# Turning tile 0 first, the weights in the attention tails, and storing a row ahead of two loads

**Profiler page.** The page is one execution under the profiler, slowest core; times in us unless marked ns, Lnnn a source line. Parts: engine busy times, 40 slices in busy tenths (PEclk is TensorE's granted clock), DMA queues, the critical chain, the costliest instruction groups (busy, mean ns, idle before and its releaser), DMA issues.

```text
span 671.7 us, 16718 instructions; the slowest of 8 cores (662.5 to 671.7 us)
## 1 busy us (share of the span) xinstructions
PE 586.2 (87%) x7273; PEld 335.1 (50%) x7273; DVE 437.8 (65%) x690; ACT 364.5 (54%) x521; POOL 193.0 (29%) x134
## 2 busy tenths in 40 slices
PE   0368888989989999999867789899999999999993
PEld 0246845675544445444334574847554445444441
DVE  3669572535799999585486674546479999821333
ACT  0677251212458887839537553122228898776553
POOL 1482023222135664203022102332213765310000
PEclk9987999989999999999889799899989999999997
DMA  8800100004375545332551040001255652002333
GB/s 271 297 5 2 34 34 2 2 3 127 75 181 143 147 120 173 120 125 63 188 191 60 28 164 2 3 1 40 89 142 148 174 162 64 21 34 93 126 125 125
DMA packets 28410, 65.56 MB, mean 98 GB/s; under 512 B 5898, under 2 KB 14130, under 8 KB 26930
## 3 DMA queue, kind: packets, MB, share of 16 engines
q1 hardware_dynamic: 27760, 64.35, 31.0%
q10 hardware_dynamic: 578, 0.15, 0.1%
HBM read 35.82 MB, written 17.83 MB: 80 GB/s over the span
## 4 chain that ended last, share of the span: by engine, by line
PE 68%; DVE 15%; DMA 7%; ACT 5%; issue 3%; POOL 1%; SPq 0%; DVEq 0%; ACTq 0%
PE banks L1414 18%; PE banks L1441 17%; PE banks L1274 10%; PE banks L1307 7%; PE banks L1314 4%; DMA pix<-L_conv_pw_w 3%; DVE feat L1046 3%; PE banks L1420 2%; PE banks L1290 2%; PE banks L1375 2%; DMA y<-feat 2%; PE banks L1376 2%; DVE bn_s L802 1%; DVE feat L839 1%; DVE stage L833 1%
## 5 line engine op out<-in xcount | busy, mean ns | idle before, releaser
L1441 PE MATMUL banks<-pix,w 128*128 128x512 f16 x768 | 172.9, 386 | 0.2
L1414 PE MATMUL banks<-pad,diag 64*64 64x512 f16 x648 | 147.1, 380 | 1.7 <-DMA att<-pad 1.7
L1416 PE MATMUL banks<-att,diag 64*64 64x512 f16 x648 | 147.2, 380 | 0.0
L1418 PE MATMUL banks<-att,diag 64*64 64x512 f16 x648 | 147.1, 380 | 0.0
L1420 PE MATMUL banks<-pad,diag 64*64 64x512 f16 x648 | 147.1, 380 | 0.0
L1441 PEld LDWEIGHTS banks<-pix,w 128*128 128x128 f16 x768 | 75.9, 100 | 92.5 <-issue 7.9
L1414 PEld LDWEIGHTS banks<-pad,diag 64*64 64x64 f16 x648 | 67.2, 107 | 65.6 <-issue 13.8
L541 POOL TENSOR_TENSOR pix<-work,pix 128x1024 f16<-128x1024 f32 x32 | 68.3, 2136 | 86.8 <-ACT pix L650 86.8
L1018 DVE SCALAR_TENSOR_TENSOR banks<-feat,small,banks 128x1024 f32<-128x1024 f32 (+1 forms) x72 | 91.3, 1271 | 2.5 <-PE banks L1420 1.1
L660 ACT ACTIVATE att<-banks,c,i 128x512 f32<-128x512 f32 x64 | 49.1, 776 | 54.0 <-PE banks L1441 37.2
L1420 PEld LDWEIGHTS banks<-pad,diag 64*64 64x64 f16 x648 | 67.2, 107 | 6.7
(11 more groups left out here) (217 smaller groups left out, 1043.7 us busy)
## 6 DMA issues: line engine op xcount, KB each, us to landing
stage<-x SPq DMA_DIRECT2D x32, 512.0 KB, 4.9
y<-feat SPq DMA_DIRECT2D x64, 256.0 KB, 2.8
att<-pad SPq DMA_DIRECT2D x128, 82.5 KB, 2.3
pad<-x SPq DMA_DIRECT2D x3, 2048.0 KB, 10.4
stage<-x SPq DMA_DIRECT2D x2, 2048.0 KB, 10.2
stage<-x SPq DMA_DIRECT2D x2, 1024.0 KB, 8.3
att<-x SPq DMA_DIRECT2D x1, 2048.0 KB, 19.7
feat<-x SPq DMA_DIRECT2D x1, 2048.0 KB, 25.6
```

The costliest lines, as they stand in the source:

```text
L1414: mm(out[1][0:H], diag[0:H, t % 2, ws, i, 0, :], img16[0:H, xs, r + HR:r + ROWS, dx:dx + WW], start=first, stop=end)
L1416: mm(out[1][H:P], diag[0:H, t % 2, ws, i, 1, :], swap[0:H, k_sw, xs, dy:dy + HR, dx:dx + WW], start=first, stop=end)
L1418: mm(out[0][0:H], diag[H:P, t % 2, ws, i, 1, :], swap[H:P, k_sw, xs, dy:dy + HR, dx:dx + WW], start=first, stop=end)
L1441: ins = mm(pw_ps[n], w16[:, t, ws, u * P:(u + 1) * P], hid[:, j, t, hs, :], start=(t == 0 and ws + hs == 0), stop=(t == T - 1 and ws == 1))
```

**Starting point.**

| | before |
|---|---|
| median of three runs | 673.92 us (672.47 to 674.32) |
| the profiled execution's own time | 673.43 us |
| its span (slowest core) | 671.7 us |
| TensorE busy | 586.2 us (87%) |
| VectorE busy | 437.8 us (65%) |
| ScalarE busy | 364.5 us (54%) |
| GpSimd busy | 193.0 us (29%) |
| TensorE's share of the chain that ended last | 68% |
| mean granted TensorE clock of this core | 0.966 |
| TensorE from 50 to 60 us | busy 8.38 of 10 us at a granted clock of 0.55 |

**Task.**

```python
# layer 0: x = x + attention(_gn(x), bases)      f is (b, 512, 4096), bases (512, 64)
b = _l2norm(bases, axis=1)
for _ in range(3):
    attention = softmax(einsum('bcn,bck->bnk', f, b), axis=2)
    attention_normed = _l1norm(attention, axis=1)
    b = _l2norm(einsum('bcn,bnk->bck', f, attention_normed), axis=1)
feats_recon = einsum('bck,bnk->bcn', b, attention)
# layer 1: x = x + conv(_gn(x))
h = relu(bn1(depthwise3x3(x) + dw_b));  h = prune(h, 4.0)
h = relu(bn2(pointwise(h, pw_w) + pw_b));  h = prune(h, 0.001)
```

**Change tried.** In the first image all eight blocks of tile 0 are turned ahead of tile 1's (the second image keeps the alternating order), the logits of tile 0 come right behind the first three blocks and those of tile 1 ahead of block 7. The bases are normalised ahead of tile 1's statistics. The weights are fetched into `pad` when tile 1 has been split, and turned two tiles at a time in the tails of attention stages 0 and 1, unscaled; the scale is applied by the two evictions. Three sets of filler matmuls are gone (16, 12, and in the first image the 8 in each of two tails). For the second image, the loads of tiles 2 and 3 are both queued behind the store of output row 1 (before: tile 2 behind row 0, tile 3 behind row 1), tile 1 is split ahead of tile 2's statistics, tile 3's statistics come ahead of `finish(b, 2)`, and the points at which ScalarE and TensorE do their parts are moved to fit.

```diff
-    BLOCKS = [(i % 2, i // 2) for i in range(NT // 2)] + [(t, i) for t in (2, 3) for i in range(NT // 4)]
+    LATE = [(t, i) for t in (2, 3) for i in range(NT // 4)]
+    BLOCKS = [[(t, i) for t in (0, 1) for i in range(NT // 4)] + LATE] + [[(i % 2, i // 2) for i in range(NT // 2)] + LATE] * (B - 1)
@@ SyncE
+                if b == 0:
+                    sp.wait_ge(wlo_ok, T)
+                    sp.dma_start(w_dram, w16[:].rearrange("p t s c -> p (t s c)")).then_inc(w_saved, 16)
...
-                    if not last and u < 2:
-                        load_x(b + 1, u + 2)
+                    if not last and u == 1:
+                        load_x(b + 1, 2)
+                        load_x(b + 1, 3)
...
+            sp.wait_ge(a_lop, 2)
             sp.dma_start(pw_raw.rearrange("p (u c) -> p u c", u=T),
@@ GpSimd, second image
-                    for t in range(1, T):
-                        pow_a(b + 1, t)
-                        lo_a(b + 1, t - 1)
-                    lo_a(b + 1, T - 1)
+                    pow_a(b + 1, 1)
+                    lo_a(b + 1, 0)
+                    lo_a(b + 1, 1)
+                    pow_a(b + 1, 2)
+                    pow_a(b + 1, 3)
+                    lo_a(b + 1, 2)
+                    lo_a(b + 1, 3)
@@ ScalarE
+                        if b == 0:
+                            for t in range(2 * s, 2 * s + 2):
+                                act.wait_ge(wt_ok, t + 1)
+                                act.activation(w16[:, t, 0, :], banks[:, 4 + t % 2, :], ACT.Identity,
+                                               scale=PW_SCALE).then_inc(whi_ok, 1)
...
-                        for k, at in enumerate(((1, 2), (1, 3), (2, 4), (2, 5), (3, 4), (3, 4), (3, 6), (3, 6))):
+                        for k, at in enumerate(((1, 3), (1, 4), (2, 1), (2, 2), (3, 2), (3, 3), (3, 5), (3, 5))):
                             if not last and (u, j) == at:
                                 hi_a(b + 1, k // 2, k % 2, b)
@@ VectorE, second image
                     low_a(nb, 0)
                     finish(b, 1)
+                    low_a(nb, 1)
                     stats_a(nb, 2)
                     spread_a(nb, 2)
-                    low_a(nb, 1)
                     scale_a(nb, 2)
+                    stats_a(nb, 3)
                     finish(b, 2)
                     take_block(nb, 0)
                     take_block(nb, 1)
-                    stats_a(nb, 3)
+                    spread_a(nb, 3)
                     take_block(nb, 3)
+                    scale_a(nb, 3)
                     take_block(nb, 5)
-                    spread_a(nb, 3)
                     low_a(nb, 2)
-                    scale_a(nb, 3)
@@ TensorE
+            def turn_weights(s):
+                pe.wait_ge(w_in, 16)
+                if s > 0:
+                    pe.wait_ge(wlo_ok, 2 * s)
+                for t in range(2 * s, 2 * s + 2):
+                    for u in range(T):
+                        ins = mm(banks[:, 4 + t % 2, u * P:(u + 1) * P], pw_raw[:, u * C + t * P:u * C + (t + 1) * P],
+                                 ident[:], start=True, stop=True)
+                    ins.then_inc(wt_ok, 1)
...
-                    if s < STAGES - 1:
+                    if s < STAGES - 1 and b == 0:
+                        turn_weights(s)
+                    elif s < STAGES - 1:
                         keep_warm(WARM_NORM, 0)
...
-                        for t, at in enumerate(((0, 5), (1, 2), (2, 6), (3, 4))):
+                        for t, at in enumerate(((0, 5), (1, 2), (2, 6), (3, 0))):
                             if (u, j) == at:
                                 stat_a(b + 1, t)
-                        for t, at in enumerate(((0, 6), (1, 4), (2, 7), (3, 5))):
+                        for t, at in enumerate(((0, 6), (1, 4), (2, 7), (3, 2))):
...
-            stat_a(0, 1)
-            spread_a(0, 1)
-            pe.wait_ge(w_in, 16)
-            for t in range(T):
-                for u in range(T):
-                    ins = mm(banks[:, t, u * P:(u + 1) * P], pw_raw[:, u * C + t * P:u * C + (t + 1) * P], scaled,
-                             start=True, stop=True)
-                ins.then_inc(setup_t, 1)
...
-            keep_warm(WARM_LOW, 4)
...
+            pe.wait_ge(a_lop, 1)
             for e in range(3):
                 turn_block(0, e)
+            for g in range(NG):
+                logits(b0_hl, g, [0])
+            stat_a(0, T - 1)
+            spread_a(0, T - 1)
             for e in range(3, EARLY):
+                if e == 7:
+                    pe.wait_ge(a_lop, 2)
+                    for g in range(NG):
+                        logits(b0_hl, g, [1])
                 turn_block(0, e)
-                if e == 5:
-                    pe.wait_ge(setup_v, SETUP_W)
-                    keep_warm(WARM_BASES, 0)
-                    pe.wait_ge(setup_v, SETUP_B0)
-                if e >= 8:
-                    logits(b0_hl, (e - 8) % NG, [(e - 8) // NG])
```

More of the change, by code:

```diff
@@ L34 @@
 SWAP_SLOTS = 3
-WARM_LOW = 16
-WARM_BASES = 12
 WARM_SOFTMAX = 7
@@ L190, in conv_preact_block @@
         setup32 = pix[:].bitcast(F32)
-        onesf, scaled, prm_rows = (work[:, 3, 0:P], setup32[:, T * C + P:T * C + 2 * P],
-                                   setup32[0:10 * T, T * C + 2 * P:T * C + 3 * P])
-        pw_raw = setup32[:, 0:T * C]
+        onesf, prm_rows = (work[:, 3, 0:P],
+                           setup32[0:10 * T, T * C + 2 * P:T * C + 3 * P])
+        pw_raw = pad[:, 0:T * C]
         small = sb("small", [P, 192], F32)
@@ L272, in conv_preact_block @@
         setup_v = sem("setup_v", 1)
-        setup_a = sem("setup_a", 1)
+        wt_ok = sem("wt_ok", 1)
+        whi_ok = sem("whi_ok", 1)
+        wlo_ok = sem("wlo_ok", 1)
         setup_t = sem("setup_t", 1)
@@ L377, in conv_preact_block, with place_T @@
         FIRST_V = 2
[L379 to L385, removed]
+        SETUP_D, SETUP_B0 = 8, 11
+        def place_T(b, e):
+            t, i = BLOCKS[b][e]
             return featT[:, 4 * i:4 * i + 4, :, t * P:(t + 1) * P]
@@ L457, in _ @@
             sp.dma_start(staged(0, 2), xv[0, 2]).then_inc(x_in[2], 16)
+            sp.dma_start(taps[:], dw_w.rearrange("(t p) o h w -> p t (o h w)", p=P)).then_inc(taps_in, 16)
+            sp.dma_start(staged(0, T - 1), xv[0, T - 1]).then_inc(x_in[T - 1], 16)
+            sp.wait_ge(a_lop, 2)
             sp.dma_start(pw_raw.rearrange("p (u c) -> p u c", u=T),
                          pw_w.rearrange("(u p) c h w -> p u (c h w)", p=P)).then_inc(w_in, 16)
-            sp.dma_start(taps[:], dw_w.rearrange("(t p) o h w -> p t (o h w)", p=P)).then_inc(taps_in, 16)
-            sp.dma_start(staged(0, T - 1), xv[0, T - 1]).then_inc(x_in[T - 1], 16)
             sp.wait_ge(taps_ok, 3)
@@ L465, in _ @@
             sp.dma_start(taps_hl[H:P, :, :, 1, :], taps_hl[0:H, :, :, 0, :]).then_inc(tsw_in, 16)
-            sp.wait_ge(setup_v, SETUP_W)
-            sp.dma_start(w_dram, w16[:].rearrange("p t s c -> p (t s c)")).then_inc(w_saved, 16)
             for b in range(B):
@@ L523, in body @@
                         diagonals(s)
-                    if s == 0:
+                    if s == 1:
                         pool.wait_ge(a_lov, nth(a_lov, b, T))
+                        pool.wait_ge(wt_ok, T)
                         pool.memset(flat16[:, :, 0:PW + 1], 0.0)
@@ L547, in body @@
                     pow_a(b + 1, 0)
-                    for t in range(1, T):
-                        pow_a(b + 1, t)
-                        lo_a(b + 1, t - 1)
-                    lo_a(b + 1, T - 1)
+                    pow_a(b + 1, 1)
[5 more added lines that the diff above has]
+                    lo_a(b + 1, 3)
             pool.wait_ge(filled, 1)
             pool.affine_select(out=ident[:], in_=ident[:], compare_op=ALU.not_equal, fill=1.0, base=0,
-                               pattern=[[-1, P]], channel_multiplier=1)
-            pool.affine_select(out=scaled, in_=scaled, compare_op=ALU.not_equal, fill=PW_SCALE, base=0,
                                pattern=[[-1, P]], channel_multiplier=1)
@@ L574, in _ @@
             pow_a(0, 0)
-            pool.wait_ge(setup_v, 3)
+            pool.wait_ge(setup_v, 5)
+            pool.tensor_tensor(b0_norm, b0_norm, half_c[0:K], ALU.pow).then_inc(setup_p, 1)
             pool.tensor_tensor(prm[:, V1, :], prm[:, V1, :], mhalf_c.to_broadcast([P, T]), ALU.pow)
@@ L580, in _ @@
             pow_a(0, 2)
-            pool.wait_ge(setup_v, 5)
-            pool.tensor_tensor(b0_norm, b0_norm, half_c[0:K], ALU.pow).then_inc(setup_p, 1)
             lo_a(0, 1)
@@ L678, in take_block @@
                 act.wait_ge(trx_ok, nth(trx_ok, b, e + 1))
-                act.activation(place_T(e),
+                act.activation(place_T(b, e),
                                tr_ps[e % 3].rearrange("p (i s c) -> p i s c", s=2, c=P),
@@ L778, in _ @@
                     if t == T - 1:
-                        take_block(0, early[h])
```

(76 more changed lines are left out.)

**After the run.** New time over old: 0.9961, so close to no change.

The changed kernel took 671.13 us (median of 18 runs) against 674.03 us for the kernel before in as many. The ratio is 0.9961, with a 95% interval from 0.995 to 0.9973. So the change gains 0.4%, 2.6 us by the ratio, and not the 8 us forecast; the time itself lies just inside the stated range. Ratios here leave out executions in which one die ran at a visibly lower clock.

A forecast was written before the change was run, and what follows sets the result against it. TensorE, busy 87% of the span, was taken as the bound, with the change acting on two stretches where it is not. 6 - 1.5 - 0.5 + 4 = 8 us, so 673.9 - 8 = 666 us, range 660 to 671.5.

The forecast's parts named there:

- The start: First image's preparation: 6 us gained from weights moved away and tile 3 ready earlier, less 1.5 us for a lower clock.
- tile 2's statistics were to lose 2.4 us of waiting: First image's start: with the weights gone, tile 2's statistics wait about 2.4 us less.
- Tile 3 was to be ready 3 us earlier: First image's start: less waiting and no weight evictions on VectorE make tile 3 ready some 3 us earlier.
- The logits of tiles 0 and 1: First image's start: about five of eight logit groups stood behind tile 3's low half; now none, another 3 us gained.
- The clock was to cost 1.5 us: Before the first image's attention: fillers are gone, TensorE idles more and runs at a lower clock, 1.5 us lost.
- The tails: Two attention tails: turning the weights there replaces fillers and a wait, nearly free; extra evictions may add 0.5 us.
- The boundary: Between the images: earlier store, split and tile 3 load, against later tile 2 load and row 2 finish; net 4 us gained.
- Row 1's store: Boundary: it took 9.80 us with tile 2's load ahead; alone it should take some 3 to 4 us.
- The finish of row 2: Boundary: its 5.39 us of work start some 3 us later, which holds ScalarE's results of row 3.
- TensorE's 9.3 us of waits for evicted blocks: Boundary: these waits, 9.3 us in all, should mostly go.
- Tile 3's x: Boundary: the second image's tile 3 input arrives about 10 us earlier.
- longer stops of TensorE at the boundary: Rival: stops some 8 us beyond freed waits, low clock eats the start's gain, 677 us; slower by over 0.3%: chance 0.07.

**Why the prediction was right in direction and wrong in size.**

The prediction said 666 us (660 to 671.5), 8 us faster. Measured were 671.13 us, inside the range, and a gain of 2.6 us by the ratio, a third of what was forecast.

**The main cause** of the small gain is the change's part at the boundary between the images. It was to gain 4 us, and it costs 3.0 us when put alone into the kernel before (ratio 1.0044). The first image's part alone gained 5.5 us (ratio 0.9919). The largest single cost found in the boundary part is the load of tile 2 of the second image, queued behind the store of output row 1. With nothing but that load order added to the first image's part, the ratio was 1.0021: 1.0% lost, about 7 us, though on another chip. The other edits give much of that back. With ScalarE's split of tiles 0 and 1 and GpSimd's order moved as well, the ratio on that same chip was 0.9941. And in the whole change, load still late, putting two of TensorE's steps for tile 2 back to back gave 0.9925, nearly what the first image's part has alone. So the late load is not a fixed price: what it costs depends on the orders behind it.

**The start: sum right, terms not.** Forecast were 6 us less 1.5 for a lower clock, and 0.5 off for the tails, so 4 us. The first update came 4.0 us earlier on the median core. That the sum fits is in part luck:

- With the weights gone, tile 2's statistics were to lose 2.4 us of waiting. That gave nothing: from the start of tile 2's statistics to the start of tile 3's it took 9.6 us before and 9.7 us after. A small VectorE instruction behind tile 2's statistics now took 1.56 us in place of 0.16 and ended with GpSimd's low half of tile 0 (39.88 and 39.86 us).
- Normalising the bases ahead of tile 1's statistics had no term. It pushed these back by 2.0 us, and the statistics behind them too.
- Tile 3 was to be ready 3 us earlier. VectorE's low half of it ended 1.4 us earlier on the median core, and GpSimd's share of it, now the later of the two, later than before (67.5 against 62.39 us on the slowest cores).
- The logits of tiles 0 and 1, done ahead of that point, were to give 3 us. The gain came from here, as far as the chain of waits shows; no run took it apart.
- The clock was to cost 1.5 us, since fillers are gone. In the chain, 96 logit matmuls took 4.80 us at a granted clock of 0.55, against 2.80 us at the full clock. But with the fillers TensorE had worked at half the clock as well: 10.4 us up to the first update, against 9.0 us after, as far as the profiles record the clock. What the fillers had been worth was not tried, so this term stays open.

**The tails: about right.** They were to cost 0.5 us. From the first to the last update of the first image it took 72.3 us before, and as long in the kernel with the boundary part alone (medians of the cores). With the weights turned there it was 73.0 us in the change and 73.7 us with the first image's part alone. On single cores it is near 72.3 or near 73.8 us in both kinds of kernel, so the cost is small and not sharply measured.

**The boundary: the step that failed.** The prediction netted it at 4 us gained; it lost 3.9 us on the median core (88.8 to 92.8 us from the finish of row 1 to the second image's first update). Its terms, in times counted from the finish of row 1 on the median core unless said otherwise:

- Row 1's store was to take 3 to 4 us. Its last piece took 7.15 us on the slowest core with nothing of x ahead of it: its own seven pieces were in front, and tile 2's load beside it. Tile 1 was to be split 6 us earlier; VectorE's low half of it ended 2.1 us earlier (20.4 against 22.5 us).
- Tile 2's x was to come 5 us later. It landed 9.0 us later (17.9 against 8.9), and with tile 1's low half ahead of them its statistics started 11.4 us later (20.4 against 8.9).
- The finish of row 2 was to start 3 us later. It started 11.7 us later (40.5 against 28.8). This is the most mis-sized term, and nearly all of it is the late start of tile 2's statistics: from there to the finish of row 2 it took 19.9 us before and 20.1 us after. What stands in between has changed, though, and it is now one thing after the other: TensorE's matmul, a chunk of 12 pointwise matmuls at half clock (5.14 us), the spread, the scaling (2.41 us) and tile 3's statistics (4.8 us). With the chunk taken out from between the statistics and the spread, the finish came 3.0 us earlier and the ratio fell to 0.9925.
- TensorE's 9.3 us of waits for evicted blocks were to go, and did (0.2 us on the slowest core). But it then stood 12.8 us at the statistics of tiles 2 and 3 and 4.9 us for results of row 3, so that all its waits came to 20.7 us, against 19.6 before.
- A lower clock at the boundary had no term. TensorE's busy time at half the clock went from 11.0 to 14.4 us there, in a stretch in which it idled only 1.6 us more. By estimate that is 1.7 of the 3.9 us.
- Tile 3's x was to arrive 10 us earlier. It landed 9.1 us earlier (337.9 against 347.0 us from the core's start), 4.7 us of which the core had already gained when it got to the finish of row 1, and that bought nothing that could be measured: with tile 3's statistics, scaling and halves back at their old places the ratio was 0.9973 against 0.9961, with overlapping intervals.

The forecast named longer stops of TensorE at the boundary as the strongest way to the other side, 8 us net. The boundary did turn into a loss, at about half that size; the start's gain outweighed it.

What helped at the boundary was the earlier split of tile 1 on ScalarE, with the points of tile 0 and GpSimd's order moved along: against the late load alone, on the same chip, the stretch fell from 93.2 to 89.9 us and the ratio from 1.0021 to 0.9941. Which of these edits did it was not taken apart. They were not tried with tile 2's load in its old place; that they would gain there is open.

One thing is read from a single profile of each kernel: before, the cores arrived at the boundary's loads at different times (tile 2's x from 317.0 to 323.1 us, after from 321.8 to 325.5). The spans spread over 9.2 us before and 4.6 us after. That would be a part of why the slowest core gained and the median did not; it was not tested by itself.

**What to carry to other kernels.**

When a store and a load share a queue, putting one first puts the other last. Ask which of the two the next in-order stop of the busiest engine hangs on; here it was the load: 8.5 us of lateness alone cost about 7 us, and much of it came back when the orders of other engines were moved too. When several steps are moved, walk the new chain from its first wait to its last and add it up; a wait that disappears is worth nothing if the engine then stands at another, as happened at the start and at the boundary. And where one engine does two small steps of a chain, put nothing long between them: with a chunk of 12 matmuls between statistics and spread the kernel was about 0.4% slower.

**What the runs showed of the hardware.**

GpSimd's part of tile 1's low half took 3.09 us in the kernel before, when VectorE's part had ended, and 5.74 us after, when both began together. VectorE's timeline of the slowest core after:

```profile
325.67 2.83 DVE L846 TENSOR_TENSOR feat<-pad,feat 128x2560 f16<-128x2560 f32 x1 [12.42 <-ACT feat L610]
```

GpSimd's timeline of the same core:

```profile
325.71 5.74 POOL L485 TENSOR_TENSOR feat<-pad,feat 128x1536 f16<-128x1536 f32 x1 [17.65 <-ACT feat L610]
```

2.83 us and 3.09 us make 5.92: the two hardly overlapped. The Trainium skill says that where VectorE has two inputs in SBUF while GpSimd's operation reads SBUF, the second one to issue "fully blocks" until the first finishes (SBUF — State Buffer, "Summary: rules for kernel authors"); by that rule, the trace agrees. VectorE lost time in the same way where GpSimd began first. GpSimd's and VectorE's timelines of the kernel before (slowest core), at the scaling of tile 2:

```profile
337.49 3.09 POOL L482 TENSOR_TENSOR feat<-pad,feat 128x1536 f16<-128x1536 f32 x1
```

```profile
337.81 4.92 DVE L833 TENSOR_SCALAR stage<-stage,small 128x4096 f32<-128x4096 f32 x1
```

After, with nothing of GpSimd's beside it, this scaling took 2.41 us. So moving GpSimd's halves off the scaling gave 2.5 us back to VectorE, and moving them onto VectorE's own halves cost 2.65 us of GpSimd's time. Neither had been in the forecast.
